# Transposing the first layer's output by way of DRAM and VectorE instead of on TensorE

### What is the reference?

```python
# layer 0
Xw = x @ Wv + bv
e = leaky_relu(sj[:, None, :] + si[:, :, None] + ab, 0.2)   # sj, si = Xw @ aw halves
A = adj * exp(e);  T = A / (sum(A, -1) + 1e-12)
H = x @ Wk[0] + bk[0] + (T @ x) @ Wk[1] + bk[1] + (T @ (T @ x)) @ Wk[2] + bk[2]
x1 = layernorm(x + relu(H))
# layer 1
agg = (adj @ x1) / max(sum(adj, -1), 1e-6)
out = layernorm(x1 + relu(concat([x1, agg]) @ W.T))
```

### Which lines change?

For graphs 6 to 25 (TILED = 6, TILED_END = 26) ScalarE's queue stores x1 to a DRAM buffer, the sync engine's queue loads it back in 32 x 32 tiles, and VectorE transposes the tiles into x1t. From iteration 8 (DEEP) on, the second layer of a graph is worked on one iteration later than before, and iteration 8 has none; the last iterations work two pieces off. The buffer `at` has five slots instead of four. The diff also brings code for row sums by squares on ScalarE, but its range of graphs is empty (SQUARES = SQUARES_END), so it never runs. Cut to its core:

```diff
-    TAIL = GRAPHS - 3
+    TAIL = GRAPHS - 4
...
+    DEEP = BY_DMA + 1
+    TILED, TILED_END = DEEP - 2, GRAPHS - 6
+    SQUARES, SQUARES_END = TILED, TILED
...
+    def later(k, since, behind):
+        if k < since:
+            return k - behind
+        return k - behind - 1 if k > since else -1
...
 # sync
+            def load_x1_tiles(c):
+                if tiled(c):
+                    sp.wait_ge(s_x1[c % 2], x1_landed(c))
+                    if tiled(c - 2):
+                        sp.wait_ge(v_x1tiles, done_x1_tiles(c - 2))
+                    for t in range(TRANSFERS):
+                        sp.dma_start(x1s[t * TILE:(t + 1) * TILE, c % 2], x1_tiles[c % 2, t]).then_inc(s_x1s[c % 2], 16)
+            def deep_iteration(k):
+                load_x1_tiles(k - 2)
+                if k > DEEP:
+                    spread_si(k + 1)
+                load_x(k + 1)
+                load_adj_tiles(k + 4)
+                store_si(k + 2)
+                store(later(k, DEEP + 1, 3))
                 load_x_tiles(k + 6)
...
 # scalar
             def high_x1(c):
-                if here(c):
-                    act.wait_ge(p_x1t, done(c))
+                if tiled(c):
+                    act.wait_ge(v_x1tiles, done_x1_tiles(c))
+                    act.wait_ge(p_g, done_block(c - 1, NB - 1))
+                    high(x1t_hi[:], x1t[:], a_x1t)
...
+            def store_x1(c):
+                if tiled(c):
+                    act.wait_ge(a_x1, done(c))
+                    if tiled(c - 2):
+                        act.wait_ge(s_x1s[c % 2], x1_landed(c - 2, TRANSFERS))
+                    act.dma_start(x1_out[c % 2], x1[:, c % 4]).then_inc(s_x1[c % 2], 16)
+            def deep_iteration(k):
+                exponentials(k)
+                high_x1(later(k, DEEP, 2))
+                high_at(later(k, DEEP, 1))
+                high_e(k)
+                copy_xw(k)
+                second_squares(later(k, DEEP + 1, 3))
+                high_g(later(k, DEEP, 2), 0)
+                high_g(later(k, DEEP, 2), 1)
+                score_sums(k + 2)
+                high_u(k + 2)
+                normalise_first(k - 1)
+                store_x1(k - 1)
+                high_xt(k + 3)
+                high_v(k)
...
 # vector
+            def transpose_x1(c):
+                if tiled(c):
+                    dve.wait_ge(s_x1s[c % 2], x1_landed(c, TRANSFERS))
+                    nc.vector.transpose(x1t[:].rearrange("p d n -> p (d n)"),
+                                        x1s[:, c % 2].rearrange("p d q b -> p (d q b)")).then_inc(v_x1tiles, 1)
+            def deep_iteration(k):
+                degree_inverse(later(k, DEEP + 1, 3))
+                aggregate(later(k, DEEP + 1, 3))
+                transpose_x1(later(k, DEEP, 2))
+                second_sum(later(k, DEEP + 1, 3))
+                edge_weights(k)
+                low_x1(later(k, DEEP, 2))
+                second_statistics(later(k, DEEP + 1, 3))
+                hops(k - 1)
+                first_sum(k - 1)
+                first_statistics(k - 1)
+                low_g(later(k, DEEP, 2), 0)
+                transpose_adj(k + 2)
+                low_g(later(k, DEEP, 2), 1)
+                low_u(k + 2)
+                row_inverse(k)
+                inner_hop(k)
                 transpose_x(k + 4)
...
 # tensor
+            def deep_iteration(k):
+                vh_product(k)
+                ev_product(k - 1)
+                go_product(later(k, DEEP, 2), 0)
+                go_product(later(k, DEEP, 2), 1)
+                u_product(k + 2)
+                eu_product(k)
+                ag_product(later(k, DEEP, 2))
+                if k > DEEP and not tiled(k - 1):
+                    transpose_x1(k - 1)
```

More of the change, by code:

```diff
@@ L21, in build, with tiled @@
     STEADY = 3
-    TAIL = GRAPHS - 3
+    TAIL = GRAPHS - 4
     SWITCH = STEADY + 2
     BY_DMA = SWITCH + 2
+    DEEP = BY_DMA + 1
+    TILED, TILED_END = DEEP - 2, GRAPHS - 6
+    SQUARES, SQUARES_END = TILED, TILED
     x_rows = x_in.rearrange("g (b p) d -> g p b d", p=P)
     out_rows = out.rearrange("g (b p) d -> g p b d", p=P)
+    x1_rows = nc.dram_tensor("x1_rows", [2, N, D], f32).ap()
     x_tiles = x_in.rearrange("g (q a) (d c b) -> g c a d q b", a=TILE, b=TILE, c=P // TILE)
     adj_tiles = adj_in.rearrange("g (q a) (d c b) -> g c a d q b", a=TILE, b=TILE, c=P // TILE)
+    x1_tiles = x1_rows.rearrange("g (q a) (d c b) -> g c a d q b", a=TILE, b=TILE, c=P // TILE)
+    x1_out = x1_rows.rearrange("g (b p) d -> g p b d", p=P)
     def here(c):
         return 0 <= c < GRAPHS
+    def tiled(c):
+        return TILED <= c < TILED_END
+    def later(k, since, behind):
+        if k < since:
+            return k - behind
+        return k - behind - 1 if k > since else -1
     def done(c):
@@ L50, in si_landed, with by_squares, done_squares, done_mv2 @@
         return 16 * ((c - BY_DMA) // 2 + 1)
+    def by_squares(c):
+        return SQUARES <= c < SQUARES_END
+    def done_squares(c):
+        return NB * (c - SQUARES + 1)
+    def done_mv2(c):
+        return (c + 1) if c < SQUARES else (SQUARES + c - SQUARES_END + 1)
+    def x1_landed(c, transfers=1):
+        return 16 * transfers * ((c - TILED) // 2 + 1)
+    def done_x1_tiles(c):
+        return (c - TILED + 1)
+    def done_x1t(c):
+        return (c + 1) if c < TILED else (TILED + c - TILED_END + 1)
     def done_tiled(c):
@@ L67, in build @@
         xt = sb("xt", [P, 3, DB, N])
-        at = sb("at", [P, 4, NB, N])
+        at = sb("at", [P, 5, NB, N])
         xt_hi, xt_lo = sb("xt_hi", [P, 3, DB, N], f32r), sb("xt_lo", [P, 3, DB, N], f32r)
@@ L82, in build @@
         x1t_hi, x1t_lo = sb("x1t_hi", [P, DB, N], f32r), sb("x1t_lo", [P, DB, N], f32r)
+        x1s = sb("x1s", [P, 2, DB, N // TILE, TILE])
+        x1t = sb("x1t", [P, DB, N])
+        sum2, squares2, squares = sb("sum2", [P, NB]), sb("squares2", [P, NB]), sb("squares", [P, NB, D])
+        minus_share = sb("minus_share", [P, NB])
         xwx = sb("xwx", [P, 2, NB, D])
@@ L133, in build @@
         s_adj = [sem(f"s_adj{i}") for i in range(2)]
+        s_x1 = [sem(f"s_x1{i}") for i in range(2)]
+        s_x1s = [sem(f"s_x1s{i}") for i in range(2)]
         s_res = [sem(f"s_res{i}") for i in range(2)]
@@ L238, in _ @@
             load_adj_tiles(6)
-            for k in range(STEADY, LAST):
+            for k in range(STEADY, DEEP):
                 iteration(k)
+            for k in range(DEEP, LAST):
+                deep_iteration(k)
+            store(LAST - 4)
             store(LAST - 3)
@@ L256, in _ @@
             nc.gpsimd.memset(minus_one[:], -1.0).then_inc(g_half, 1)
+            nc.gpsimd.memset(minus_share[:], -1.0 / D).then_inc(g_half, 1)
             nc.gpsimd.memset(ln_eps[:], LN_EPS).then_inc(g_half, 1)
@@ L265, in _ @@
             nc.gpsimd.memset(g_lo[:, :, D:D + ONES].bitcast(f32), 0.0).then_inc(g_ones, 1)
-            gp.wait_ge(g_half, 3)
+            gp.wait_ge(g_half, 4)
             def low(dst, src, hi, finished):
@@ L278, in deviation, with deviation_of_squares @@
                 return nc.gpsimd.tensor_tensor(ln_shift[:, layer], ln_shift[:, layer], ln_rstd[:, layer], ALU.mult)
+            def deviation_of_squares():
+                nc.gpsimd.tensor_tensor(ln_shift[:, 1], sum2[:], minus_share[:], ALU.mult)
+                nc.gpsimd.tensor_scalar(ln_var[:, 1], squares2[:], 1.0 / D ** 3, LN_EPS, ALU.mult, ALU.add)
+                gp.drain()
+                nc.gpsimd.tensor_tensor(ln_rstd[:, 1], ln_var[:, 1], minus_half[:], ALU.pow)
+                gp.drain()
+                nc.gpsimd.tensor_tensor(ln_shift[:, 1], ln_shift[:, 1], ln_rstd[:, 1], ALU.mult)
             def inverse_deviation_last():
@@ L293, in low_at @@
                     gp.wait_ge(a_at, done(c))
-                    low(at_lo[:, c % 2], at[:, c % 4], at_hi[:, c % 2], g_at)
+                    low(at_lo[:, c % 2], at[:, c % 5], at_hi[:, c % 2], g_at)
             def low_e(c):
@@ L319, in normalise_second @@
                 if here(c):
-                    gp.wait_ge(v_mv2, done(c))
                     if here(c - 2):
                         gp.wait_ge(s_res[c % 2], landed(c - 2))
-                    deviation(1, mv2)
+                    if by_squares(c):
+                        gp.wait_ge(a_squares, done_squares(c))
+                        deviation_of_squares()
+                    else:
+                        gp.wait_ge(v_mv2, done_mv2(c))
+                        deviation(1, mv2)
                     gp.drain()
@@ L339, in iteration @@
                     low_xt(k + 3)
-                low_at(k)
+                if k < DEEP - 1:
+                    low_at(k)
+            def deep_iteration(k):
+                low_e(k)
+                deviation_first(k - 1)
+                normalise_second(later(k, DEEP + 1, 3))
+                low_v(k)
+                add_bias(k)
+                low_xt(k + 3)
+                low_at(k - 1)
             gp.wait_ge(s_bk, 16)
```

(155 more changed lines are left out.)

4 lines of the change are left out of this document (3 added, 1 removed).

### What does the profiler show before the change?

How to read it: one execution, slowest core, us unless ns; L and a number is a source line. 1 busy time by engine, 2 the same in 40 slices (tenths; PEclk the granted TensorE clock), 3 DMA queues, 4 the chain that set the end, 5 groups by cost and what they waited for, 6 DMA issues and landing times.

```text
span 408.2 us, 8082 instructions
## 1 busy us (share of the span) xinstructions
PE 394.6 (97%) x2479; PEld 351.9 (86%) x2479; DVE 334.7 (82%) x894; ACT 269.3 (66%) x553; POOL 305.9 (75%) x487
## 2 busy tenths in 40 slices
PE   8999999999999999999999999999999999999882
PEld 5888899888899899889999988899899889988771
DVE  4587888688888888898888888888888898887885
ACT  3667777476777666677766676777666677766541
POOL 1146687688888888888888888888888888876553
PEclk9999999999999999999999999999999999999997
DMA  7756455156554544555455555545355533331002
GB/s 186 141 87 117 86 104 110 35 109 117 91 99 102 107 87 106 112 94 115 90 111 95 95 105 118 92 96 115 73 108 108 111 85 75 64 62 30 26 27 77
DMA packets 157120, 38.44 MB, mean 94 GB/s; under 512 B 136211, under 2 KB 156820, under 8 KB 157078
## 3 DMA queue, kind: packets, MB, share of 16 engines
q1 hardware_dynamic: 156656, 37.67, 46.0%
q10 hardware_dynamic: 422, 0.27, 0.2%
HBM read 29.50 MB, written 8.41 MB: 93 GB/s over the span
## 4 chain that ended last, share of the span: by engine, by line
PE 85%; issue 4%; POOL 3%; POOLq 3%; ACT 3%; DVE 1%; DVEq 0%
PE vh_ps L930 30%; PE go_ps L930 29%; PE u_ps L930 11%; PE e_ps L930 10%; PE ta_ps L938 4%; POOLq L277 1%; POOLq L275 1%; POOL xw L310 1%; POOL res L326 1%; PE vh_ps L972 1%; PE go_ps L944 1%; ACT x L476 1%; ACT xw L419 0%; ACT z L409 0%; DVE et L698 0%
## 5 line engine op out<-in xcount | busy, mean ns | idle before, releaser
L458 ACT ACTIVATE xwx<-go_ps 128x256 f32<-128x256 f32 x60 | 23.1, 385 | 49.7 <-PE go_ps L930 49.5
L269 POOL TENSOR_TENSOR v_lo<-v,v_hi 128x512 fp32r<-128x512 f32 x30 | 38.9, 1298 | 18.5 <-ACT v_hi L386 18.4
L276 POOL TENSOR_TENSOR ln_rstd<-ln_var,minus_half 128x2 f32<-128x2 f32 x63 | 44.3, 704 | 8.9
L629 DVE BATCH_NORM_STATS2 bn<-y 128x6 f32<-128x256 f32 x126 | 47.1, 416 | 1.0
L310 POOL TENSOR_TENSOR xw<-xw,bias 128x512 f32<-128x512 f32 x32 | 41.6, 1299 | 3.6 <-ACT xw L419 3.6
L930 PE MATMUL vh_ps<-w_lo,xt_hi 128*128 128x512 f32 x128 | 43.5, 421 | 0.3 <-DVE v L777 0.3
L269 POOL TENSOR_TENSOR xt_lo<-xt,xt_hi 128x512 fp32r<-128x512 f32 x30 | 39.0, 1301 | 5.3 <-ACT xt_hi L386 5.3
L601 DVE TENSOR_TENSOR u_lo<-u_ps,u_hi 128x512 fp32r<-128x512 f32 x32 | 22.0, 687 | 25.1 <-ACT u_hi L386 25.1
L269 POOL TENSOR_TENSOR at_lo<-at,at_hi 128x512 fp32r<-128x512 f32 x31 | 40.2, 1298 | 1.8 <-ACT at_hi L386 1.8
L930 PE MATMUL vh_ps<-w_hi,xt_lo 128*128 128x512 f32 x128 | 40.2, 395 | 0.0
L930 PE MATMUL vh_ps<-w_hi,xt_hi 128*128 128x512 f32 x128 | 40.1, 394 | 0.0
(11 more groups left out here) (142 smaller groups left out, 1212.2 us busy)
## 6 DMA issues: line engine op xcount, KB each, us to landing
x<-in_x SPq DMA_DIRECT2D x32, 256.0 KB, 2.8
adjs<-in_adj SPq DMA_DIRECT2D x128, 64.0 KB, 3.2
result<-res SPq DMA_DIRECT2D x31, 256.0 KB, 3.9
xs<-in_x SPq DMA_DIRECT2D x120, 64.0 KB, 2.8
si_all<-si_rows SPq DMA_DIRECT2D x25, 128.0 KB, 4.0
wk<-in_L_gnn_Wk SPq DMA_DIRECT2D x3, 256.0 KB, 6.0
wcat<-in_L_gnn_W SPq DMA_DIRECT2D x1, 512.0 KB, 4.1
si_rows<-scores SPq DMA_DIRECT2D x25, 1.0 KB, 3.7
```

Source lines behind the costliest of these rows:

```text
L269: nc.gpsimd.tensor_tensor(dst, src, hi.bitcast(f32), ALU.subtract).then_inc(finished, 1)
L276: nc.gpsimd.tensor_tensor(ln_rstd[:, layer], ln_var[:, layer], minus_half[:], ALU.pow)
L458: nc.scalar.activation(xwx[:, c % 2, b], go_bank(c)[:, b, D:2 * D], ACT.Copy)
L629: nc.vector.bn_stats(bn[:, b], y[:, b])
```

### What were the times without the change?

| | |
|---|---|
| time, median of 3 runs | 409.5 us (409.25 to 409.96) |
| the profiled execution: its own time, its span | 410.01 us, 408.2 us |
| TensorE (PE) busy | 394.6 us, 97% of the span |
| VectorE (DVE) busy | 334.7 us, 82% |
| GpSimd (POOL) busy | 305.9 us, 75% |
| ScalarE (ACT) busy | 269.3 us, 66% |
| main DMA queue | 156656 packets, 37.67 MB, 46.0% of 16 engines |

### What was predicted before the run?

TensorE was taken to bound the kernel in mid kernel; 409.5 us less 6 us for the removed transposes plus 1.5 us for the later second layer gave 405.0 us, range 401.5 to 410.0.

### Did it help?

The kernel now needs 6.1% more time.

The changed kernel takes 434.4 us (median of 4 runs, 433.6 to 435.5), where the kernel before takes 409.4 us: a ratio of 1.0612 with a 95% interval of 1.0594 to 1.063. It is 25.0 us slower. The profiled execution took 435.12 us, with a span of 433.3 us.

The account below looks back on a forecast made before the run.

Parts of the forecast that it names:

- what TensorE gives up: Mid kernel: four x1 transposes leave TensorE, 0.46 us a graph; 0.3 us of it can be had, 6 us in all.
- one more VectorE transpose a graph fits: Mid kernel: VectorE gains about 0.70 us a graph, busy 10.8 of 11.5 us; fits, only just, in slack before u_lo.
- The estimate of 1.5 us lost for the later second layer: Iteration 8 has too little for TensorE; the end, busy 28.34 of 38 us, gets the missed piece back: 1.5 us lost.
- the transfers should be hidden: Mid kernel: x1's DRAM round trip has more than a graph's time; it and the transfers stay hidden, DMA share 0.51 before.
- The named risk: Mid kernel: VectorE's transpose or added transfers delay u_lo, v and next vh, 0.3 us a graph; about 412 us; slower 0.20.

### Why was the prediction wrong?

The prediction was 405.0 us, from a gain of 6 us in mid kernel and a loss of 1.5 us at the end. The kernel took 434.4 us against 409.4 us. It lost the 25.0 us to two things. In mid kernel, VectorE's low part of x1, x1t_lo, now reads two SBUF operands while GpSimd reads SBUF, and takes 1.68 us instead of 0.68, just ahead of a product that waits for it; with its source put back into PSUM alone the time fell by 13.1 us. And the later second layer alone, with no trip through DRAM, cost 10.0 us, nearly all at the end. Two steps of the prediction failed, one in each part.

**What bounds the kernel, and what TensorE gives up: right in kind.** TensorE ran without a gap in the kernel before. The prediction gave the four transposes 0.46 us a graph, of which 0.3 us could be had, since the next graph's product vh then waits for VectorE's v. With x1's transposed tiles put in PSUM, the time from the start of TensorE's last matmuls ahead of the transposes to that of vh was 0.32 us in one graph, against 0.60 us in one of before, so 0.28 us was had there; the undisturbed graphs took 11.56 us against 11.79, 0.23 us less.

**That one more VectorE transpose a graph fits, and is all that VectorE gains: the step that failed, in mid kernel.** The transpose itself was priced rightly (0.702 us), and it does fit: added alone to the kernel before, it left the time at 409.2 us. What the step left out is in the same diff, in the line that computes the low part of x1: its source moved from a PSUM bank to an SBUF tile. VectorE then reads two SBUF operands while GpSimd is reading SBUF too, and the instruction went from 0.68 to 1.68 us, with GpSimd's next one going from 1.30 to 1.74 us. The diff had also moved this instruction behind the second sum and the edge weights, just ahead of the product go that waits for it, and TensorE stood still there for 0.77 us a graph. The chain of a graph is then closed: from u_lo's start to x1t_lo's end VectorE needs 7.09 us (200.38 to 207.47), and from go's start through u, ScalarE's scores and u_hi to the next u_lo 5.30 us (207.61 to 212.91), together with the signal between them 12.53 us. With x1t put in PSUM alone, x1t_lo took 0.68 us, the undisturbed graph 11.56 us, and the kernel 421.35 instead of 434.4 us. That is 13.1 us of the 25.0, and in the profiled execution the whole steady loss: iterations 10 to 27 took 210.4 us, where the changed kernel needs 225.8 and the kernel before 212.2. The same two operands in the kernel before, where the instruction ends 2 us before go, cost nothing (409.6 us).

That GpSimd is the other party is read from the traces: the two instructions end one after the other in both kernels that have the pair. The form of the instruction by itself is not slow. In the kernel before, VectorE computes et_lo from two SBUF operands near the end, while GpSimd is idle between 367.77 and 369.59:

```profile
368.50 0.66 DVE L601 TENSOR_TENSOR et_lo<-et,et_hi 128x512 fp32r<-128x512 f32 x1
```

It takes 0.66 us. The Trainium skill, "SBUF — State Buffer", section "Who interferes with whom", says that a VectorE instruction with two SBUF inputs contends with a GpSimd instruction that reads SBUF, that the lock is exclusive, so that the second to start waits for the first to finish, and that a VectorE instruction with one SBUF input does not contend, outside its 2-port modes. The trace agrees: 1.68 us with two such inputs beside a running GpSimd instruction, 0.66 us with two beside an idle GpSimd, and 0.68 us with one.

**The estimate of 1.5 us lost for the later second layer: the second step that failed.** With the later second layer alone, and every x1 still transposed by TensorE, the kernel took 419.2 us, 10.0 us over before. The prediction weighed the amount of work and took the end for a place with room, since TensorE was busy for only 28.34 of 38 us there. But one more graph in each engine's fixed sequence made new waits. In the profiled execution of that kernel, the longest of its four (422.2 us), iterations 28 to 30 took 11.7 us more than before. The caught-up products are 4.3 us of TensorE (2.80 for go and 1.47 for ag in the chain of the kernel's steady part). The rest is waiting, and a lower granted clock of TensorE after the longest wait, 0.79 from 374 to 382 us. With two GpSimd steps exchanged and no work removed, the time fell by 2.8 us to 416.4 us, and the clock stayed at 1.00 there. Two kernels with the same order at the end, one at a clock of 0.79 and one at 1.00 in the same place, took 15.24 and 13.91 us for that iteration, so the clock is worth about 1.3 us where it fell. The start gave little back: the iteration without a second layer was 1.7 us shorter and the one behind it 1.3 us longer.

**That the transfers should be hidden: right for this kernel, but by no margin.** In the changed kernel nothing in mid kernel waited for a transfer, at 12.54 us a graph. As soon as the graph took 11.56 us, some graphs waited up to 1.5 us for si_all, and with si_all loaded first they waited up to 1.6 us for the x1 tiles instead, and the time rose from 421.35 to 426.55 us. The DMA share of 0.51 that the prediction leaned on did not show how near this was. What was full was the sync engine's issuing: 11.59 of 11.96 us, where one graph's loads and stores in the kernel before (from 201.44 on) took 7.9 us of 11.8. How much of it is the number of issues and how much the busier DMA engines (a share of 0.76) stays open.

**The named risk** was VectorE reaching u_lo late, 0.3 us more a graph and 412 us. The side was right. The instruction that came late was x1t_lo, not u_lo, which still waited 0.51 us for u_hi.

The two causes, each measured alone, give 13.1 + 10.0 = 23.1 us of the 25.0. The kernel with x1t in PSUM (418.9 to 424.1 us) and the one with the later layer alone (419.0 to 422.2 us) can't be told apart: what the first gains a graph it loses again by waiting for DMA and by the one graph whose x1t stayed in SBUF. How these divide was not measured.

### What carries over to other kernels?

- When a change moves an operand from PSUM to SBUF, look at every instruction that reads it, not only at the new ones: two SBUF operands on VectorE beside a busy GpSimd made one 0.68 us instruction 1.68 us. Writing the transpose's result to PSUM instead gave 13.1 us back.
- Busy shares tell whether added work fits in time, not whether it fits in order. Follow the chain of one period through the new order and see which instruction now ends just ahead of a waiting product; and count an issuing engine's own time a period, as for any other engine.
- Idle time at the end of a pipeline is not room by itself. A graph deferred to it cost 10.0 us for 4.3 us of products; exchanging two steps gave 2.8 us of it back.

### What did the runs show of the hardware?

- A VectorE transpose of 128x512 fp32 in 32 x 32 tiles can write to PSUM: 717 ns, against 702 ns to SBUF.
- A VectorE instruction with two SBUF operands and a GpSimd instruction that reads SBUF wait for each other almost in full: x1t_lo took 0.90 us when it began 0.35 us before GpSimd's instruction ended and 1.67 us when it began 1.12 us before, so in both cases it ended 0.55 us after that end, where it takes 0.66 us alone. GpSimd's next instruction grew by 0.44 and 0.45 us.
- Four tile loads of 64 KB each took the sync engine 2.6 us to issue, often 3.0 or more when the DMA share was 0.76; one 256 KB load of whole rows mostly took 0.38 to 0.43 us.
- TensorE's four fp32 transposes of 128x128 took 0.46 us of weight loads together in the steady part.
- TensorE's granted clock fell after the engine had stood idle: 0.63 over 4 us after a wait of 2.1 us, and 0.79 over 8 us at the end. In one of two kernels with the same order there it stayed at 1.00, at the same busy time of 5.37 of 8 us.
